# Two graph layers on one core: x loaded by partition quadrants from three engines, outputs stored by quadrants

### What is the reference?

```python
def layer0(x, adj, weight, bias):          # weight: 256 x 128
    a = adj.astype(x.dtype)
    deg = jnp.sum(a, axis=1, keepdims=True)
    x1 = a @ x / deg
    return jnp.concatenate([x1, x], axis=1) @ weight + bias

def layer1(x, adj, W, a):                  # W: 128 x 128, a: 256
    h = x @ W.T
    e = (h @ a[:128])[:, None] + (h @ a[128:])[None, :]
    e = jnp.where(adj == 0, -jnp.inf, e)
    return jax.nn.softmax(e, axis=1) @ h

x = layernorm(x + layer0(x, adj, weight, bias))
x = layernorm(x + layer1(x, adj, W, a))
```

### What was edited?

x is loaded by 20 transfers instead of 16. Four small ones bring the first four blocks of each quadrant of 32 partitions (64 KB each), two from SP and two from ScalarE. Then each quarter of the blocks is loaded by four transfers of one quadrant each (256 KB, the first quarter 192 KB): the quadrants 0 and 1 from SP, 2 and 3 from ScalarE for the first quarter and from GpSimd for the others. In a transfer the outer dimension in SBUF is now the 32 partitions of a quadrant; before, the DRAM side was four quadrants of 32 partitions in one transfer. TensorE waits by quarter instead of by group, GpSimd's first gather still for three quarters of x. Each store of output rows becomes four, one for each quadrant, and the last rows are stored by SP and ScalarE.

```diff
--- before.py
+++ after.py
@@ -96,8 +96,8 @@
     e_dram = nc.dram_tensor("g_e_row", (TILES, P), fp32, kind="Internal").ap()
 
     adj_chunks = adj.rearrange("i (a j) -> (i a) j", a=NQ)
-    x_groups = x.rearrange("(a g w c) f -> g a w (c f)", a=NQ, w=QUAD, c=BYTES)
-    out_groups = out.rearrange("(a g w c) f -> g a w (c f)", a=NQ, w=QUAD, c=BYTES)
+    x_quarters = x.rearrange("(a s b w c) f -> s a w b (c f)", a=NQ, s=QUARTERS, b=NB // QUARTERS, w=QUAD, c=BYTES)
+    out_groups = out.rearrange("(a g w c) f -> g a w c f", a=NQ, w=QUAD, c=BYTES)
 
     adj_tiles = adj.rearrange("(t p) j -> t p j", p=P)
     x_tiles = x.rearrange("(t p) f -> t p f", p=P)
@@ -198,7 +198,9 @@
         ps_xT_late, ps_v_late = ps_catT, ps_y
         g_banks = [ps_agg[1], ps_small]
 
-        s_x = [sem(f"x_landed{j}") for j in range(GROUPS)]
+        s_xfirst = sem("x_first_words_landed")
+        s_x = [sem(f"x_landed{s}") for s in range(QUARTERS)]
+        s_xp = [sem(f"x_lower_landed{s}") for s in range(QUARTERS)]
         s_const = sem("w0_landed")
         s_bias = sem("bias_landed")
         s_const1 = sem("w1_and_a_landed")
@@ -364,14 +366,32 @@
         def weighted_at(g):
             return exponents_at(g) + 1
 
-        ALL_STORED = [16 * sum(1 for j in range(GROUPS - 1) if j % 4 == s) for s in range(4)]
+        ALL_STORED = [16 * NQ * sum(1 for j in range(GROUPS - 1) if j % 4 == s) for s in range(4)]
+
+
+        def load_first_words(eng, a):
+            eng.dma_start(x_all[QUAD * a:QUAD * (a + 1), 0:BYTES, :].rearrange("p c f -> p (c f)"),
+                          x_quarters[0, a][:, 0, :]).then_inc(s_xfirst, 16)
+
+        def load_x(eng, s, a, landed):
+            first = 1 if s == 0 else 0
+            eng.dma_start(x_all[QUAD * a:QUAD * (a + 1), QBLK * s + BYTES * first:QBLK * (s + 1), :]
+                          .rearrange("p (b c) f -> p b (c f)", c=BYTES), x_quarters[s, a][:, first:, :])\
+                .then_inc(landed, 16)
+
+        def store_last_rows(eng, a):
+            j = GROUPS - 1
+            eng.dma_start(out_groups[loads[j], a, :, GROUP - 1, :],
+                          y_out[QUAD * a:QUAD * (a + 1), j % 4, GROUP - 1, :]).then_inc(s_outl, 16)
 
 
         @block.sync
         def _(sp):
-            for j in range(GROUPS):
-                sp.dma_start(x_all[:, GROUP * j:GROUP * (j + 1), :].rearrange("p c f -> p (c f)"), x_groups[j])\
-                    .then_inc(s_x[j], 16)
+            for a in (0, 1):
+                load_first_words(sp, a)
+            for s in range(QUARTERS):
+                for a in (0, 1):
+                    load_x(sp, s, a, s_x[s])
             sp.dma_start(w1_sb[:, :], w1).then_inc(s_const1, 16)
             sp.dma_start(a2_sb[:, :], a1[F:2 * F].rearrange("(p o) -> p o", o=1)).then_inc(s_const1, 16)
 
@@ -407,8 +427,9 @@
 
             def store_rows(j):
                 sp.wait_ge(s_out, last_turn(j) + 1)
-                sp.dma_start(out_groups[loads[j]], y_out[:, j % 4, :, :].rearrange("p c f -> p (c f)"))\
-                    .then_inc(s_outst[j % 4], 16)
+                for a in range(NQ):
+                    sp.dma_start(out_groups[loads[j], a], y_out[QUAD * a:QUAD * (a + 1), j % 4, :, :])\
+                        .then_inc(s_outst[j % 4], 16)
 
             sp.wait_ge(s_conv, NQ * TILES)
             for j in range(1, 5):
@@ -425,14 +446,15 @@
                 store_rows(j + 1)
             j = GROUPS - 1
             sp.wait_ge(s_out, TILES - 1)
-            sp.dma_start(out_groups[loads[j], :, :, 0:(GROUP - 1) * F],
-                         y_out[:, j % 4, 0:GROUP - 1, :].rearrange("p c f -> p (c f)")).then_inc(s_outl, 16)
+            for a in range(NQ):
+                sp.dma_start(out_groups[loads[j], a, :, 0:GROUP - 1, :],
+                             y_out[QUAD * a:QUAD * (a + 1), j % 4, 0:GROUP - 1, :]).then_inc(s_outl, 16)
             sp.wait_ge(s_out, TILES)
-            sp.dma_start(out_groups[loads[j], :, :, (GROUP - 1) * F:GROUP * F], y_out[:, j % 4, GROUP - 1, :])\
-                .then_inc(s_outl, 16)
+            store_last_rows(sp, 0)
+            store_last_rows(sp, 1)
             for s in range(4):
                 sp.wait_ge(s_outst[s], ALL_STORED[s])
-            sp.wait_ge(s_outl, 16 * 2)
+            sp.wait_ge(s_outl, 16 * 2 * NQ)
 
             sp.wait_ge(s_flag, 1)
             general = sp.value_load(flag[0:1, 0:1], min_val=0, max_val=1)
@@ -457,7 +479,11 @@
 
         @block.scalar
         def _(act):
+            for a in (2, 3):
+                load_first_words(act, a)
             act.dma_start(w0_sb[:, :, :], w0.rearrange("(c p) f -> p c f", p=P)).then_inc(s_const, 16)
+            for a in (2, 3):
+                load_x(act, 0, a, s_x[0])
             act.dma_start(bias[:, :], b0.rearrange("(o f) -> o f", o=1).to_broadcast([P, F])).then_inc(s_bias, 16)
             act.wait_ge(s_fill, 1)
             act.activation(std[:, 0:1], eps[:, :], ACT.Copy)
@@ -559,6 +585,10 @@
                 act.activation(std[:, u % 2:u % 2 + 1], mean_var[:, u % 2, 1:2], ACT.Sqrt, bias=eps[:, :])\
                     .then_inc(s_std1, 1)
 
+            act.wait_ge(s_out, TILES)
+            store_last_rows(act, 2)
+            store_last_rows(act, 3)
+
             act.wait_ge(s_flag, 1)
             general = act.value_load(flag[0:1, 0:1], min_val=0, max_val=1)
             with act.If(general == 0):
@@ -591,7 +621,13 @@
         @block.tensor
         def _(pe):
             def transpose_x(j):
-                pe.wait_ge(s_x[j], 16)
+                if j == 0:
+                    pe.wait_ge(s_xfirst, 16 * NQ)
+                elif j < QUARTERS:
+                    pe.wait_ge(s_x[0], 16 * NQ)
+                else:
+                    pe.wait_ge(s_x[j // QUARTERS], 16 * 2)
+                    pe.wait_ge(s_xp[j // QUARTERS], 16 * 2)
                 wait(pe, s_xTc[j % 2], j // 2)
                 for c in range(GROUP):
                     last = pe.transpose(ps_xT[j % 2][:, c * P:(c + 1) * P], x_all[:, GROUP * j + c, :], ident[:, :])
@@ -1061,7 +1097,7 @@
                 j = order_of[g]
                 dve.wait_ge(s_rstd1, u + 1)
                 if c == 0:
-                    wait(dve, s_outst[j % 4], 16 * (j // 4))
+                    wait(dve, s_outst[j % 4], 16 * NQ * (j // 4))
                 dve.tensor_scalar(y_out[:, j % 4, c, :], z[:, u % 2, :], mean_var[:, u % 2, 0:1],
                                   rstd[:, u % 2:u % 2 + 1], ALU.subtract, ALU.mult).then_inc(s_out, 1)
 
@@ -1214,11 +1250,15 @@
             pool.wait_ge(s_id, 1)
             pool.affine_select(out=ident[:, :], in_=ident[:, :], compare_op=ALU.not_equal, fill=1.0, base=0,
                                pattern=[[-1, P]], channel_multiplier=1).then_inc(s_fill, 1)
+            for s in range(1, QUARTERS):
+                for a in (2, 3):
+                    load_x(pool, s, a, s_xp[s])
             for a in range(NQ):
                 pool.iota(chunk[QUAD * a:QUAD * (a + 1), :], pattern=[[0, 1]], base=a,
                           channel_multiplier=NQ * BYTES).then_inc(s_chunk, 1)
                 pool.wait_ge(s_chunk, a + 1)
-            pool.wait_ge(s_x[GROUPS * 3 // 4 - 1], 16)
+            pool.wait_ge(s_x[2], 16 * 2)
+            pool.wait_ge(s_xp[2], 16 * 2)
 
             def load(t, r):
                 m = NQ * t + r
```

### What did one profiled run look like?

The page is one execution under the profiler, slowest core; times in us unless marked ns, Lnnn a source line. Parts: engine busy times, 40 slices in busy tenths (PEclk is TensorE's granted clock), DMA queues, the critical chain, the costliest instruction groups (busy, mean ns, idle before and its releaser), DMA issues.

```text
span 1084.8 us, 21982 instructions
## 1 busy us (share of the span) xinstructions
PE 1009.0 (93%) x8783; PEld 879.1 (81%) x8783; DVE 678.0 (63%) x1599; ACT 612.4 (56%) x630; POOL 277.3 (26%) x269
## 2 busy tenths in 40 slices
PE   6359898898899999999999999999999999999996
PEld 6348777787787888888888888888888888888885
DVE  2237767777767677778666766555553755656654
ACT  2349779888878888888777676757421110000000
POOL 0215444334343344444332323222000000000000
PEclk9869999998999999999999999999999999999998
DMA  2779999999999999999999999999330022222011
GB/s 92 235 247 419 423 421 420 423 421 421 422 420 422 421 417 416 414 421 421 405 397 354 371 340 362 321 332 320 120 125 2 11 84 84 84 82 67 29 42 32
DMA packets 50382, 305.36 MB, mean 281 GB/s; under 512 B 5348, under 2 KB 6628, under 8 KB 16740
## 3 DMA queue, kind: packets, MB, share of 16 engines
q0 software_dynamic: 36864, 268.45, 62.5%
q1 hardware_dynamic: 12996, 35.25, 9.1%
q10 hardware_dynamic: 416, 0.20, 0.1%
HBM read 286.29 MB, written 17.59 MB: 280 GB/s over the span
## 4 chain that ended last, share of the span: by engine, by line
PE 61%; DMA 27%; ACT 5%; SPq 3%; issue 2%; DVE 1%; POOL 0%; ACTq 0%; DVEq 0%
PE ps_agg L342 34%; DMA adj_in<-in_adj_dram,chunk 24%; PE ps_part L342 22%; ACT edges L489 4%; PE ps_y L342 4%; DMA x_all<-in_x_dram 3%; SPq L373 3%; PE ps_h L666 1%; PE ps_x1T L659 0%; POOL adj_in L1227 0%; DVE packed L844 0%; DVE edgesT L831 0%; PE ps_y L604 0%; PE ps_h L604 0%; ACT L505 0%
## 5 line engine op out<-in xcount | busy, mean ns | idle before, releaser
L342 PE MATMUL ps_agg<-parts,edgesT 128*128 128x257 f16 (+1 forms) x5312 | 620.5, 276 | 29.3 <-DVE edgesT L831 29.3
L342 PEld LDWEIGHTS ps_agg<-parts,edgesT 128*128 128x128 fp8e4 x5312 | 523.8, 99 | 113.0 <-DVE edgesT L831 33.1
L489 ACT ACTIVATE edges<-adj_in 128x2048 fp8e4<-128x2048 int32 x256 | 480.8, 1904 | 74.0 <-DMA adj_in<-in_adj_dram,chunk 70.4
L1227 POOL DMA_INDIRECT adj_in<-in_adj_dram,chunk x256 | 275.8, 1077 | 481.0 <-ACT edges L489 435.6
L831 DVE STREAM_TRANSPOSE edgesT<-edges 128x512 uint32<-128x512 uint32 x256 | 168.3, 691 | 74.1 <-ACT edges L489 73.3
L342 PE MATMUL ps_part<-parts,edgesT 128*128 128x258 f16 x1664 | 194.6, 273 | 0.0
L342 PEld LDWEIGHTS ps_part<-parts,edgesT 128*128 128x128 fp8e4 x1664 | 162.6, 98 | 22.8
L559 ACT ACTIVATE std<-mean_var,eps 128x1 f32<-128x1 f32 x64 | 18.9, 295 | 204.2 <-DVE mean_var L1052 204.2
L844 DVE SCALAR_TENSOR_TENSOR packed<-edgesT,packed 128x2048 uint32<-128x2048 uint32 x48 | 109.8, 2288 | 0.1
L342 PE MATMUL ps_part<-parts,packed 128*128 128x258 f16 x836 | 96.4, 273 | 0.0
L342 PEld LDWEIGHTS ps_part<-parts,packed 128*128 128x128 fp8e4 x836 | 81.7, 98 | 11.8
(11 more groups left out here) (117 smaller groups left out, 594.2 us busy)
## 6 DMA issues: line engine op xcount, KB each, us to landing
x_all<-in_x_dram SPq DMA_DIRECT2D x16, 256.0 KB
adj_in<-in_adj_dram,chunk POOLq DMA_INDIRECT x256
out_dram<-edges SPq DMA_DIRECT2D x15, 256.0 KB
partial_sums<-partial SPq DMA_DIRECT2D x13, 258.0 KB
adj_in<-partial_sums SPq DMA_DIRECT2D x13, 258.0 KB, 5.9
packed_adj<-packed SPq DMA_DIRECT2D x3, 1024.0 KB
adj_in<-packed_adj SPq DMA_DIRECT2D x2, 1024.0 KB, 6.6
packed<-packed_adj SPq DMA_DIRECT2D x1, 1024.0 KB, 5.5
```

What stands on the lines that cost most here:

```text
L342: done = eng.matmul(bank[:, 0:cols], rows[:, n // BYTES, n % BYTES, :], moving[:, n, :], start=(n == first), stop=(n == last))
L489: act.activation(edges[:, r // 2, r % 2, :], adj_in[:, m % SLOTS, :], ACT.Copy, scale=EDGE[t % GROUP], saturate=False).then_inc(s_conv, 1)
L1227: pool.indirect_dma_start(adj_in[:, m % SLOTS, :], None, adj_chunks, bass.IndirectOffsetOnAxis(chunk[:, 0:1], 0), element_offset=first_row ...
```

### What were the times without the change?

| stretch, us | TensorE busy, us | granted clock | DMA share | GB/s |
|---|---|---|---|---|
| 0 to 10 | 3.79 | 1.00 | 0.23 | 76 |
| 10 to 20 | 9.54 | 1.00 | 0.26 | 102 |
| 20 to 30 | 6.20 | 1.00 | 0.27 | 104 |
| 37 to 45 | 2.81 | 0.97 | 0.86 | 265 |
| 45 to 55 | 2.92 | 0.50 | 1.02 | 348 |
| 55 to 67 | 1.95 | 0.50 | 0.98 | 344 |
| 67 to 75 | 4.94 | 0.70 | 0.20 | 79 |
| 75 to 110 | 34.74 | 0.95 | 0.97 | 390 |
| 760 to 1076 | 315.28 | 1.00 | 0.19 | 64 |
| 1076 to 1085 | 0.00 | 0.66 | 0.12 | 34 |

### What did the forecast say?

The prediction took the start of the adjacency stream, set by the load of x, to bound the end. From 1087 us it took 37 us for the earlier contraction and 1 us for the stores: 1049 us, range 1042 to 1062.

### Faster or slower?

The edit saved 2.6% of the run time.

The kernel after takes 1058.5 us (median of 6 runs, 1057.5 to 1059.26), against 1086.97 us before (6 runs, 1086.44 to 1087.42): a ratio of 0.9739, 95% interval 0.9726 to 0.9751. It is faster by 28.5 us. The span of the profile went from 1084.8 to 1057.2 us.

A forecast was written before the change was run, and what follows sets the result against it.

The forecast's parts named there:

- A quarter of the engines serves a transfer with four outer entries: Load of x before the change: four outer entries use a quarter of the 16 DMA engines, hence 101 to 102 GB/s.
- More issuers were counted as part of the cause: Load of x: 32 outer entries and three issuers together were to bring 4 MB in 10 to 12 us.
- A start that is earlier by some microseconds ends the kernel earlier by as many: Start of the adjacency stream and first large contraction: 37 us earlier there was to end the kernel 37 us earlier.
- x at 350 to 420 GB/s once all engines serve it: Load of x: 4 MB in 10 to 12 us, x there at about 14 us, gathers from about 12 us.
- 30 us for the groups of x, with the conversions between them: Groups of x before the contraction: 15 groups some 27 us, three 1.9 us conversions between them about 3 us.
- second rival: First groups of x: TensorE clock at half costs part of the gain, about 1060 us; no chance of its own given.
- One microsecond from the last group to the contraction: After the groups of x: conversion and transpose of the last quarter, then the contraction starts at about 38 us.
- A microsecond from the stores: Tail of the kernel: the split output stores save at most 1 us.

### Why the prediction came out on the right side, and what it mis-sized

The main cause of the measured outcome: before, x came in 256 KB transfers with four outer entries each, which together moved 102 GB/s at a DMA share of 0.26, so that GpSimd's first gather waited until 36.9 us and the first contraction until 75.3 us. With 32 outer entries the DMA engines are full, the first gather goes out at 18.8 us and the contraction starts at 47.9 us, and the kernel ends 28.5 us earlier.

- **A quarter of the engines serves a transfer with four outer entries: right, and shown.** With 128 outer entries in each transfer, from the same issuer, in the same size, count and span of partitions (other rows of x went to each partition), x moved at 387 GB/s and the kernel took 1052.53 us; with two outer entries, in transfers of half the size, x moved at 51 GB/s and the kernel took 1128.66 us. The DMA share was 0.26 with four entries and 0.13 with two, about four and two of the 16 engines. The Trainium skill, "DMA: Bandwidth & Descriptors", section "Why a DMA increments its semaphore by 16 and not by 1", says that a transfer takes the largest number of engines, up to 16, that divides the slowest dimension of both sides. The traces agree: shares of 0.26 and 0.13, rates of 102 and 51 GB/s.
- **More issuers were counted as part of the cause; they are not.** The prediction named 32 outer entries and three issuers together. With transfers of one quadrant, 32 outer entries, all issued by SP, the kernel took 1058.05 us against 1058.5 with three issuers.
- **A start that is earlier by some microseconds ends the kernel earlier by as many: right.** The contraction started 27.4 us earlier and the time fell by 28.5 us; with two outer entries it started 42.3 us later and the time rose by 41.8 us. In all five kernels in which the load of x differs from the one before, shift and gain agree within 2.5 us. The stretches behind the start kept their DMA share and rate.
- **x at 350 to 420 GB/s once all engines serve it: mis-sized.** It moved 250 GB/s from 10 us to 20 us at a DMA share of 1.01; group 1 of x started at 11.8 us and not at 7, and the first gather went out at 18.8 us and not at 12. The step took the rate of the adjacency stream, 421 GB/s, for a transfer of another shape. The same rows written from one queue to 32 neighbouring partitions moved 222 to 227 GB/s and to every fourth partition 372 GB/s; other rows, over all 128 partitions, moved 387 GB/s. So a quadrant was a slow target in these runs. The Trainium skill, "SBUF — State Buffer", section "Door 1: The DMA port swizzle", says that partitions 0 to 31 reach 8 of the 16 ports through which DMA enters SBUF, with about 218 GB/s as the limit. The 222 to 227 GB/s of the one-queue run lie close to that, and a little above it. The rate is not all of the delay: by 11.8 us the queues had moved 2.45 MB, while the first quarter of x, for which group 1 waits, is 1 MB with its first blocks. 0.77 MB of the 2.45 came through GpSimd's queue, which carries later quarters alone, so the order across three queues delayed the first quarter too; no run separates the two. And even at 387 GB/s, over all 128 partitions, the first gather went out at 14.5 us.
- **30 us for the groups of x, with the conversions between them: mis-sized by 3.5 us.** From group 1 at 11.8 us to the last split at 45.3 us it was 33.5 us. Where x lay ready a group took 1.33 us (18.85 to 20.18 us), less than the 1.6 us of the sum. But TensorE, which had waited 5.5 us for x, ran at a granted clock of 0.69 from 10 us to 20 us (its first product with the weight took 1.92 us, later ones 1.06). From 25.1 us to 27.3 us ScalarE sat idle, with its input made since 24.4 us; TensorE, behind it, waited 2.6 us up to 29.3 us, and from 30 us to 34 us its granted clock was 0.59. So the prediction's second rival, a clock at half in the first groups and about 1060 us, came true in part. With 128 outer entries, where TensorE waited less and the granted clock was 1.00 from 10 us to 34 us, the same stretch took 30.6 us, although ScalarE sat idle there too; the clock is thus likely a part of the 3.5 us, but no run isolated it.
- **One microsecond from the last group to the contraction: mis-sized.** The last conversion (1.90 us) and the transpose (0.71 us) follow the last split, 2.6 us in all. The prediction named them and gave them about 1 us in its sum.
- **A microsecond from the stores: it was none.** With the split stores alone the kernel took 1086.72 us against 1086.83, and from the last issue to the end it is 5.8 us with either form. The issue of two small stores took SP 2.05 us where one took 0.54 us.

The three terms at the start, 4.8, 3.5 and 1.6 us, are the 9.9 us between the predicted start of 38 us and the 47.9 us of the trace. With 128 outer entries, at 387 GB/s and in order from one queue, the start was at 39.8 us, near the predicted one, and the gain 34.3 us of the 38 forecast: the load of x was the larger part of the miss.

Two things stay open. Quadrants of both halves of the partitions, loaded at once from different queues, gave 250 GB/s and not twice 227; no run isolated that. And the idle time of ScalarE that ends 7 to 9 us after the first gather (2.2 us after the change, 2.3 us with every fourth partition, 3.0 us with quadrants from SP and with 128 outer entries) has no cause in the trace; no run tried to remove it. Behind it the load to every fourth partition lost its lead: its gathers started 4.3 us earlier than after the change, but its granted clock was 0.50 from 24 us to 30 us, its contraction started 0.9 us earlier, and it took 1056.3 us.

### What carries over to other kernels?

Where a load runs far below the rate of the others at a low DMA share, look at the outermost dimension of its access pattern: it may take only a few DMA engines, and a reordering there is worth more than another issuer. Then look at the partitions: a full DMA share does not mean a full rate, and 32 neighbouring partitions took 1.7 times as long for the same bytes as 128 (387 against 227 GB/s). In a kernel whose later stages are bound by the stream or by TensorE, price a change of the load by the time at which the first large contraction starts.

### What did the runs show of the hardware that was not expected?

DMA engines that were full, at shares of 1.01 to 1.07 of 16 engines' time, moved 227 GB/s to 32 neighbouring partitions and 372 GB/s to 32 partitions four apart. One queue kept all of them busy. And cutting each transfer over four quadrants into two over two quadrants each, with the same rows in the same runs of 2 KB, halved the rate, from 102 to 51 GB/s.
